# A fused two-layer convolution block: small DMA transfers moved to ScalarE's queue, bulk loads and stores kept on SyncE's, twelve statistics chunks between the loops

### What does this kernel compute?

```python
def _gn(v, G=32, eps=1e-5):            # group norm, no scale or shift
    g = v.reshape(B_, G, C_ // G, H_, W_)
    m = mean(g, axis=(2, 3, 4)); s = var(g, axis=(2, 3, 4))
    return ((g - m) / sqrt(s + eps)).reshape(v.shape)

# layer 0: 3x3 convolution, 64 -> 64 channels, weights and bias masked by channel
w_eff = weight * channel_mask[:, None, None, None] * input_channel_mask[None, :, None, None]
x = x + conv3x3(_gn(x), w_eff) + (bias * channel_mask)[None, :, None, None]

# layer 1: 16 of the 64 channels go through a 1x31 and a 31x1 depthwise filter, then a 1x1 mix and gelu
v = _gn(x)
x1, x2 = v[:, :16], v[:, 16:]
x1 = dwconv(x1, w_1xk, b_1xk)          # along a row
x1 = dwconv(x1, w_kx1, b_kx1)          # along a column
x = x + gelu(einsum('bchw,oc->bohw', concatenate((x1, x2), 1), w1) + b1)
```

### What does the change do?

`save`, `load_d` and `restore` (split channels only, 56 to 224 KB each) are now issued by ScalarE, the stores of the result by SyncE. In `phase` ScalarE issues `restore(n, j)` ahead of the gelu of chunk j and `save(m, j - 1)` behind it. After the last filtered plane ScalarE waits for the plane stores and issues the first two `load_d`. Between the loops 12 statistics chunks are read instead of 16, through four buffers (two of them those of the result) instead of two; the first four are loaded ahead of the planes and read on VectorE ahead of the first plane. The other 16 are read in the loop. Conv chunk 1 of the next image is made at the start of `between`, ahead of the second norm's matmuls; for this the vertical filter uses two PSUM banks instead of four.

```diff
-    SA = 16
+    SB = 12
     SA0 = 8
+    SX = CH - SB
...
+        def early(m):
+
+            return SA0 if isinstance(m, int) and m == 1 else SB
+
+        def stats_home(m, k):
+            return first[k % 4 if k < early(m) else k % 2]
+
+        def stats_sem(m, k):
+            return s_in[k % 4 if k < early(m) else k % 2]
+
+        def stats_count(m, k):
+
+            e = early(m)
+            use = k // 4 if k < e else e // 4 + (k - e) // 2
+            b = k % 4 if k < e else k % 2
+            if isinstance(m, int) and m == 1:
+                return 32 * (use + 1)
+            per = SB // 4 + (SX // 2 if b < 2 else 0)
+            before = SA0 // 4 + ((CH - SA0) // 2 if b < 2 else 0)
+            return 32 * (before + per * (m - 2) + use + 1)
+
...
             def load_stats(m, k):
-                sp.wait_ge(stat_used, m * CH + k + 2)
+                e = early(m)
+                if k < 4:
+                    sp.wait_ge(stat_used, m * CH + 3)
+                else:
+                    sp.wait_ge(stat_used, m * CH + k - (4 if k < e + 2 else 2) + 4)
                 for h, half in enumerate(halves):
                     r = HH * h + BL * k
-                    sp.dma_start(xs[half, k % 2], x[m][:, r:r + BL, :]).then_inc(s_in[k % 2], 16)
+                    sp.dma_start(stats_home(m, k)[half], x[m][:, r:r + BL, :]).then_inc(stats_sem(m, k), 16)
+
+            def store(n, j):
+                sp.wait_ge(sum_done, n * CH + j + 2)
+                for h, half in enumerate(halves):
+                    r = HH * h + BL * j
+                    sp.dma_start(out[n][:, r:r + BL, :], result(n, j)[half]).then_inc(o_out[j % 4], 16)
...
-            def save(m, c):
-                sp.wait_ge(evac_done, m * CH + c + 1 + EV0)
-                for h in range(2):
-                    r = HH * h + BL * c
-                    sp.dma_start(s_dram[:, r:r + BL, :], x1[C * h:C * h + SPLIT, BL * c:BL * c + BL, :]
-                                 ).then_inc(saved, 16)
-
-            def load_d(q):
-                k = DG * BL
-                for h in range(2):
-                    r = HH * h + k * q
-                    sp.dma_start(x1[C * h:C * h + SPLIT, k * q:k * q + k, :], d_dram[:, r:r + k, :]
-                                 ).then_inc(d_in[q], 16)
-
-            def restore(n, j):
-                sp.wait_ge(mix_done, n * CH + j + 1)
-                if j >= 4:
-                    sp.wait_ge(sum_done, n * CH + j - 2)
-                for h in range(2):
-                    r = HH * h + BL * j
-                    sp.dma_start(x1[C * h:C * h + SPLIT, BL * j:BL * j + BL, :], s_dram[:, r:r + BL, :]
-                                 ).then_inc(r_in[j % 4], 16)
...
             def phase(n, mix, conv, stats):
                 m = n + 1
-                ahead = SA if mix else SA0
+                ahead = SB if mix else SA0
                 for j in range(CH):
-                    if mix:
-                        if j % DG == 0 and j // DG + 2 < CH // DG:
-                            load_d(j // DG + 2)
-                        restore(n, j)
+                    if mix and j:
+                        store(n, j - 1)
                     if conv:
-                        if j:
-                            save(m, j - 1)
                         if j + 6 < CH:
                             load_x(m, j + 6)
                         elif stats:
@@ -295,9 +300,17 @@
                         skew_out()
                     if not mix and j == 3:
                         toe_back()
+                if mix:
+                    store(n, CH - 1)
 
             def between(n, conv, stats):
-                save(n, CH - 1)
+                if stats:
+                    for k in range(2):
+                        load_stats(n + 2, k)
+                    for u in (2, 3):
+                        sp.wait_ge(o_out[u], 1 + 32 * OU * n)
+                    for k in range(2, 4):
+                        load_stats(n + 2, k)
                 sp.wait_ge(saved, (n + 1) * 32 * CH)
 
                 def load_plane(c):
@@ -306,24 +319,11 @@
 
                 for c in range(4):
                     load_plane(c)
-                if stats:
-                    for k in range(2):
-                        load_stats(n + 2, k)
                 for c in range(SPLIT - 4):
                     sp.wait_ge(va_done, n * SPLIT + c + 1)
                     load_plane(c + 4)
-                    if stats and c >= 2:
-                        load_stats(n + 2, c)
-                if stats:
-                    for k in range(SPLIT - 4, SA):
-                        load_stats(n + 2, k)
-                for u in range(4):
-                    sp.wait_ge(d_out[u], 1 + (n + 1) * 16 * QS)
-                for q in range(2):
-                    load_d(q)
-                if stats:
-                    for k in range(SA, SA + 2):
-                        load_stats(n + 2, k)
+                    if stats and c + 4 < SB + 2:
+                        load_stats(n + 2, c + 4)
...
+            def save(m, c):
+                act.wait_ge(evac_done, m * CH + c + 1 + EV0)
+                for h in range(2):
+                    r = HH * h + BL * c
+                    act.dma_start(s_dram[:, r:r + BL, :], x1[C * h:C * h + SPLIT, BL * c:BL * c + BL, :]
+                                 ).then_inc(saved, 16)
+
+            def load_d(q):
+                k = DG * BL
+                for h in range(2):
+                    r = HH * h + k * q
+                    act.dma_start(x1[C * h:C * h + SPLIT, k * q:k * q + k, :], d_dram[:, r:r + k, :]
+                                 ).then_inc(d_in[q], 16)
+
+            def restore(n, j):
+                act.wait_ge(mix_done, n * CH + j + 1)
+                if j >= 4:
+                    act.wait_ge(sum_done, n * CH + j - 2)
+                for h in range(2):
+                    r = HH * h + BL * j
+                    act.dma_start(x1[C * h:C * h + SPLIT, BL * j:BL * j + BL, :], s_dram[:, r:r + BL, :]
+                                 ).then_inc(r_in[j % 4], 16)
+
             def phase(n, mix, conv, stats):
                 m = n + 1
-                lag = 2 if last(n) else 1
-
-                def store(j):
-                    act.wait_ge(sum_done, n * CH + j + 2)
-                    for h, half in enumerate(halves):
-                        r = HH * h + BL * j
-                        act.dma_start(out[n][:, r:r + BL, :], result(n, j)[half]).then_inc(o_out[j % 4], 16)
 
                 for j in range(CH):
                     if conv:
@@ -397,7 +413,11 @@
                         if j == 4:
                             norm_edge(m, 0)
                     if mix:
-                        act.wait_ge(mix_done, n * CH + j + 1)
+                        if j % DG == 0 and j // DG + 2 < CH // DG:
+                            load_d(j // DG + 2)
+                        restore(n, j)
+                        if stats and j < 2:
+                            act.wait_ge(stat_used, (m + 1) * CH + SB + 3)
                         if last(n) and j >= 2:
                             act.wait_ge(o_out[j % 4], 1 + 32 * (OU * n + j // 4))
                         else:
@@ -408,11 +428,10 @@
                             ins = nc.scalar.activation(flat(g[halves[h], 2:4]), ps[halves[1 - h], b + 1, 0:N],
                                                        ACT.Gelu, bias=v[halves[h], BU:BU + 1], scale=1.0)
                         ins.then_inc(gelu_done, 1)
-                        if j >= lag:
-                            store(j - lag)
-                if mix:
-                    for j in range(CH - lag, CH):
-                        store(j)
...
                     act.wait_ge(va_done, n * SPLIT + c + 1)
                     act.wait_ge(vb_done, n * SPLIT + c + 1)
-                    nc.scalar.copy(flat(pa[:, c % 4]), ps[0:HH, 2 + c % 4, 0:N]).then_inc(pa_done, 1)
+                    nc.scalar.copy(flat(pa[:, c % 4]), ps[0:HH, 4 + c % 2, 0:N]).then_inc(pa_done, 1)
...
                 for c in range(SPLIT - 3, SPLIT):
                     store_plane(c)
+                for u in range(4):
+                    act.wait_ge(d_out[u], 1 + (n + 1) * 16 * QS)
+                for q in range(2):
+                    load_d(q)
...
             def phase(n, mix, conv, stats):
                 m = n + 1
-                if conv:
+                if not mix:
                     conv_chunk(m, 1)
                 if mix:
                     mix_chunk(n, 0)
...
             def between(n, conv, stats):
+                if conv:
+                    conv_chunk(n + 1, 1)
                 group(g2_step, G2_STEPS * n + 2, g2_mm, 2, mv[:, 1, 0:1])
                 group(g2_step, G2_STEPS * n + 5, g2_mm, 3, col(VE2))
...
-                    pe.wait_ge(pa_done, n * SPLIT + c + 1)
-                    filtered(ps[0:HH, 2 + c % 4, :], [zt[:, c % 4, k] for k in range(2)], toe[:, c, :]
+                    pe.wait_ge(pa_done, n * SPLIT + c + 3)
```

(31 more changed lines are left out.)

### What does the profiler show before the change?

How to read it: one execution, slowest core, us unless ns; L and a number is a source line. 1 busy time by engine, 2 the same in 40 slices (tenths; PEclk the granted TensorE clock), 3 DMA queues, 4 the chain that set the end, 5 groups by cost and what they waited for, 6 DMA issues and landing times.

```text
span 4744.6 us, 149542 instructions
## 1 busy us (share of the span) xinstructions
PE 3535.9 (75%) x60162; PEld 2550.7 (54%) x60162; DVE 3185.0 (67%) x4936; ACT 2146.2 (45%) x2845; POOL 17.7 (0%) x36
## 2 busy tenths in 40 slices
PE   1787868677686886858768687686877768688876
PEld 1564546545465564645546456464655546456553
DVE  5767758577585766847668476675857758576673
ACT  1334535345353444535445354453544535345445
POOL 0000000000000000000000000000000000000000
PEclk9998989889898888979989798897988989899996
DMA  8758687776877768677686776868777687775657
GB/s 200 189 150 198 170 208 190 186 198 167 203 193 185 198 165 219 185 188 199 175 212 175 189 203 179 208 174 204 199 186 199 166 207 193 185 199 163 168 141 211
DMA packets 414688, 892.74 MB, mean 188 GB/s; under 512 B 85316, under 2 KB 209348, under 8 KB 410308
## 3 DMA queue, kind: packets, MB, share of 16 engines
q1 hardware_dynamic: 280772, 625.09, 52.9%
q10 hardware_dynamic: 133120, 256.97, 19.3%
HBM read 569.77 MB, written 311.95 MB: 186 GB/s over the span
## 4 chain that ended last, share of the span: by engine, by line
issue 90%; DMA 3%; PE 3%; DVE 1%; SPq 1%; ACT 0%; POOL 0%; ACTq 0%; POOLq 0%; DVEq 0%
PE ps L507 1%; DMA x<-s_x_split 1%; DMA xs<-in_x 1%; DMA gt<-in_x 1%; DMA out_y<-gt 1%; PE ps L593 0%; PE ps L595 0%; PE ps L526 0%; DVE x L770 0%; DMA out_y<-xs 0%; DVE gt L759 0%; SPq L227 0%; DVE st L630 0%; DMA x<-s_dw_out 0%; SPq L186 0%
## 5 line engine op out<-in xcount | busy, mean ns | idle before, releaser
L507 PE MATMUL ps<-zh,wt 64*64 64x448 f16 (+1 forms) x34560 | 1775.1, 358 | 516.2 <-DVE x L770 498.7
L507 PEld LDWEIGHTS ps<-zh,wt 64*64 64x64 f16 x34560 | 1240.2, 113 | 1185.7 <-issue 884.4
L357 ACT ACTIVATE zh<-xt,v 128x896 f16<-128x896 f32 x448 | 509.2, 1137 | 1743.9 <-PE ps L507 1370.6
L507 PE MATMUL ps<-zl,wt 64*64 64x448 f16 (+1 forms) x17280 | 873.5, 336 | 0.0
L630 DVE BATCH_NORM_STATS2 st<-xs 128x6 f32<-128x448 f32 (+1 forms) x868 | 498.2, 616 | 502.8 <-DMA xs<-in_x 502.2
L759 DVE SCALAR_TENSOR_TENSOR gt<-gt,v,x 128x896 f32<-128x896 f32 x434 | 497.2, 1146 | 415.8 <-DMA x<-s_x_split 371.1
L507 PEld LDWEIGHTS ps<-zl,wt 64*64 64x64 f16 x17280 | 611.3, 106 | 175.6
L733 DVE TENSOR_TENSOR zl<-z,zh 128x896 f16<-128x896 f32 x448 | 485.7, 1084 | 302.0 <-ACT z L360 300.2
L526 PE MATMUL ps<-x,w1n 64*64 64x448 f32 x3584 | 473.5, 592 | 219.8 <-DMA x<-s_dw_out 111.3
L770 DVE SCALAR_TENSOR_TENSOR x<-ps,v,xt 64x448 f32<-64x448 f32 x896 | 612.3, 683 | 13.4
L408 ACT ACTIVATE gt<-ps,v 64x448 f32<-64x448 f32 x868 | 545.7, 629 | 10.9
(11 more groups left out here) (95 smaller groups left out, 1335.9 us busy)
## 6 DMA issues: line engine op xcount, KB each, us to landing
xt<-in_x SPq DMA_DIRECT2D x896, 224.0 KB, 4.0
xs<-in_x SPq DMA_DIRECT2D x868, 224.0 KB, 4.3
out_y<-gt ACTq DMA_DIRECT2D x868, 224.0 KB, 3.4
s_x_split<-x SPq DMA_DIRECT2D x896, 56.0 KB, 3.1
zt<-s_x_split SPq DMA_DIRECT2D x256, 196.0 KB, 4.0
s_dw_out<-dwt ACTq DMA_DIRECT2D x256, 196.0 KB, 3.6
x<-s_dw_out SPq DMA_DIRECT2D x224, 224.0 KB, 6.1
x<-s_x_split SPq DMA_DIRECT2D x896, 56.0 KB, 2.9
```

The source lines that it names most:

```text
L357: nc.scalar.activation(zh[:, ring(c), 1:W + 1], xt[:, c % XS], ACT.Identity, bias=col(NB1), scale=col(R1)).then_inc(zh_done, 1)
L507: ins = nc.tensor.matmul(ps[tile_of(h, g), conv_bank(c) + g, e * W:(e + rows) * W], wt[halves[h], hl, 3 * ky + kx, :], zz[halves[h], row:r ...
```

### How fast was the old version?

| what | value |
|---|---|
| median of three executions | 4763.9 us (4743.95 to 4765.19) |
| profiled execution, its own time | 4746.5 us |
| its span | 4744.6 us |
| TensorE busy (PE) | 3535.9 us, 75% |
| VectorE busy (DVE) | 3185.0 us, 67% |
| ScalarE busy (ACT) | 2146.2 us, 45% |
| bytes moved by DMA | 892.74 MB, mean 188 GB/s |
| mean granted TensorE clock | 0.893 |

### What happened to the run time?

New time over old: 1.030, so slower.

The changed kernel takes 4893.3 us (median of four, 4888.8 to 4902.2) against 4759.8 us: 1.030 times the time before, interval 1.0276 to 1.032. It is slower by 133 us; 4570 had been forecast, range 4450 to 4710.

A forecast was written before the change was run, and what follows sets the result against it. Chunk loop held mainly by TensorE and the chain add, conv evacuation, next conv; plane stage held by the DMA engines. -84 - 90 - 70 + 36 = -208 gives about 4560 us; predicted 4570, range 4450 to 4710.

The forecast's parts named there:

- Four statistics chunks out of the plane stage: Plane stage between loops: four of sixteen 459 KB chunks leave, 7.7 us at 239 GB/s, counted as 6, 14 images: -84 us.
- new limits: Plane stage: the last planes will meet limits other than DMA, so 6 us are counted instead of 7.7.
- Hand-over to the loop: Plane stage to loop: own queue for small loads saves 1.5 us on planes, 4.5 on the restore, 15 times: -90 us.
- Adds in the loop wait less for restores: Loop: of 290 us of adds' waits outside hand-overs, half goes and half of that reaches the end: -70 us.
- Conv chunk ahead of the second norm: Before the second norm: the early conv chunk delays that norm's small matmuls by about 1 us: +16 us.
- four more statistics chunks in the loop: Loop, VectorE: four more statistics chunks per loop, 1.15 us each, a third counted: +20 us.
- The strongest other way: Loop, ScalarE: two restore issues (0.77 us) delay each gelu, 448 chunks, 345 us, time about 4860 us; slower given 0.10.

### Why was the prediction wrong?

The kernel became 133 us slower (4759.8 to 4893.3), and a gain of about 200 had been forecast. The main cause is that the restores of the split channels land late, above all in every fourth chunk (7.6 us after their issue instead of 5.7), for two things that act together. One was there before: the load of filtered planes (448 KB in two transfers, in packets of 14336 bytes) is issued ahead of the 112 KB restore, now by about 1 us, in the same queue, just when the add, the evacuation and the next conv wait for that restore. The other is new: SyncE no longer waits for the mix, and sends its 448 KB stores and loads ahead of the restore. Undoing either takes off more than the whole loss. With the load moved behind the gelu and the save, and nothing else changed, the kernel took 4597.5 us: 296 us less than the changed kernel, and 3.3% less than before (interval 2.9 to 3.75%). With SyncE's wait put back alone it took 4725.1 us, 168 less. The forecast's range (4450 to 4710) would have held the first.

Point by point, with the trace's mean per image times fourteen images, unless said:

- **Four statistics chunks out of the plane stage, -84 us forecast.** Right and under-sized: 54.1 to 43.9 us per image, -143 us. The DMA engines had 1.4 MB less to move in the stage (10.5 instead of 11.9) and moved it faster, at 238 GB/s instead of 220; by these means an estimated 6.5 us of the 10.2 are the bytes and the rest the rate. The 1.7 us taken off for new limits were not needed.
- **Hand-over to the loop, -90 us forecast.** Right in kind, half in size: -0.9 us for the filtered planes, -1.9 us from mix to first add, some -40 us. The forecast put the late restore down to 1.8 MB of statistics in the shared queue; the rows show 0.9 MB between the first load and the restore. With every small transfer back on SyncE's queue, but the statistics gone from that place, the time from mix to first add was 7.5 us instead of 11.4. But in the kernel before, statistics and queue kept, moving the load of filtered planes that stands directly ahead of the restore was worth nearly as much: it took 8.2 us. So both had delayed it, and the forecast had seen only one. On ScalarE's queue it was 9.5 us, with that load still directly ahead; with the load behind it was 6.8, the 4.6 us less that had been forecast.
- **Adds in the loop wait less for restores, -70 us forecast.** This step failed, and it decided the result: loops of 199.1 us became 218.5, +272 us in fourteen images and +17 in the fifteenth, which reads no statistics. The forecast took a queue of their own to be enough to make the restores quick. It did not look at what else was in that queue, nor at what the restore's wait had held back in the other: restores of chunks 4, 8, 12 and 16 took 5.7 us to land before and 7.6 after, and the adds' wait for restores grew from 371 to 547 us where it was to fall by 145. Even with the load moved the relief is small: a loop of 201.2 us against 203.3 in the same kernel with its queues put back, 29 us in fourteen images; in the fifteenth, without statistics, that loop was 5.8 us longer (193.2 against 187.4).
- **Why the same order had cost less before.** SyncE, too, issued load and then restore. Moving that load behind the restore in the kernel before took off only 1.1 us of the loop. What had changed is the traffic around it: SyncE's wait for the mix, which went with the restore, had also held its loads of x back, and the stores had stood behind the gelu on ScalarE. With that wait put back alone the restores of these chunks landed in 6.2 us instead of 7.6, and in 6.3 with all queues put back. Put back with the load moved, it made the kernel 34 us slower (4631.5). So in these kernels free-running bulk transfers cost time while the load stood ahead of the restore, and saved some once it stood behind. How much of the loss passes through each chunk is not separated: 11.1 of 19.4 us fall in the four intervals with a load, the rest in others, and some 6 us of the loop are TensorE's own busy time at a lower granted clock (0.915 instead of 0.953; 0.954 with the load moved).
- **Queue order or shared engines.** With the load issued at about the same moment from SyncE's queue the restores took 5.8 us to land, and with it issued later 4.0. The 7.6 us of the changed kernel are no fair match for the 5.8, since that edit also held SyncE's stores back until the conv. The kernel that holds them back alike, with load and restore in one queue, has 6.2: of the delay a second queue took 0.3 us off, and the restore's issue came 0.5 us earlier. Most of it stays as long as the load is issued ahead. The Trainium skill, page "DMA: Bandwidth & Descriptors", sections "Queues, rings and completion order" and "Issuing engines are not separate DMA queues", says that transfers issued by SyncE and ScalarE run on the same 16 engines, which take turns between queues packet by packet. By that rule a second queue does not free the restore of a load issued ahead of it, and the 5.8 us beside 6.2 and 4.0 agree.
- **Conv chunk ahead of the second norm, +16 us forecast; four more statistics chunks in the loop, +20.** Both under-sized. The conv held the norm's first matmul back by 1.0 us, as forecast. But VectorE began the norm 1.2 us later after the last evacuation, so that the norm was ready 1.8 us later, and the planes, issued behind four statistics chunks, made the first plane later by another 2.0: +53 us. With the queues put back the loop was 4.2 us longer than before, which gives +59 us for what else moved into it; in the one loop that reads no statistics it was 3.1 us shorter, so the statistics are the likely part.
- **The strongest other way, 4860 us.** The time came near it, and not by it. It had ScalarE's activations wait for two restore issues. In the trace the gelu begins 0.2 us later behind its mix than before (0.35 in chunks with a load), and the kernel of 4597.5 us, too, issues both restores ahead of every gelu.

The terms add up: 10.3 us per image, fourteen times (+144), +16 for the fifteenth, +2 for the last and -7 before the first give 155 us, the difference of the two spans (4744.6 and 4900.3).

### What carries over to other kernels?

When transfers get a queue of their own, list that queue in program order and ask of every transfer on the critical chain what is issued in the microsecond ahead of it; a prefetch that isn't needed for eight more chunks goes behind it. A wait that leaves an engine together with the transfer it belonged to may have paced the other transfers of that queue as well; look at what will now be issued earlier. And a wait put down to a transfer is not yet a reason for a new queue: first look at which bytes are issued in front of it, in any queue.

### What did the runs show of the hardware that was not expected?

- In the DMA records of the changed kernel a packet of 14336 bytes takes 1.28 us on average and one of 3584 bytes on the same queue 0.22 us: four times the bytes in six times the time.
- DMA issues on ScalarE's queue run beside its activations: at 2498.11 and 2498.65 it issued restores while it executed the activation that began at 2497.55. Two more issues per chunk moved the gelu by 0.2 us, not by the 0.8 us or so that two issues take.
- With SyncE's stores held back alike, the restore behind a load of filtered planes landed in 6.2 us when both were in one queue and in 5.8 us when the load was in the other; with the load issued behind the restore it took 4.0 us (3.8 with the stores held back).
- Where the device loop over the images begins anew, TensorE began its first conv 1.9 us after the evacuation that it follows (2393.67 to 2395.55), and VectorE its next instruction 3.8 us after the last one (2394.86 to 2398.65). In the kernel before, VectorE's pause there was 2.0 us (2333.42 to 2335.45). At the same place of the two images that lie at the ends of that loop, where it does not turn back, the pauses of the changed kernel were 0.04 us on VectorE and under 0.3 on TensorE.
